# The last two graphs' layers in another order on TensorE, and their low halves formed by VectorE

### What does this kernel compute?

```python
def _gcn_layer(x, adj, W, b):
    support = jnp.einsum('bnf,fh->bnh', x, W)
    return jnp.einsum('bnm,bmh->bnh', adj, support) + b
x = jax.nn.relu(_gcn_layer(batch_graph, adj, W1, b1))
x = jax.nn.relu(_gcn_layer(x, adj, W2, b2))
out = _gcn_layer(x, adj, W3, b3)
...
x = x + _L1_gnn_ref(_layernorm(x, axis=-1), adj, ...)
```

### Which lines change?

TensorE does `support(0, LAST)` ahead of `aggregate(2, PENULT)`, and `aggregate(1, LAST)` ahead of `support(2, PENULT)`. For layers 1 and 2 of LAST the copy to `aT` by ScalarE and the subtraction by GpSimd are gone: ScalarE writes `aT_hi` alone, and VectorE subtracts it from bank 7. ScalarE's order of work is otherwise as it was.

```diff
@@ GpSimd
             add_b3(LAST)
             split_agg(2, PENULT)
-            split_agg(1, LAST)
-            split_agg(2, LAST)
@@ ScalarE
+            def hi_last(l):
+                act.wait_ge(sem(f"agg{l}_done"), B)
+                act.wait_ge(sem(f"sup{l}_done"), B - 1)
+                nc.scalar.copy(aT_hi[l][:, :], bank[7][:, 0:D]).then_inc(sem(f"aT{l}_kept"), 1)
...
             hi_agg(0, LAST, keep=False)
             hi_agg(2, PENULT)
             relu(0, LAST)
-            hi_agg(1, LAST)
+            hi_last(1)
             relu(1, LAST)
-            hi_agg(2, LAST)
+            hi_last(2)
@@ VectorE
+            def low_last(l):
+                dve.wait_ge(sem(f"aT{l}_kept"), B)
+                dve.wait_ge(sem(f"sup{l}_done"), B - 1)
+                nc.vector.tensor_tensor(aT_lo[l][:, :], bank[7][:, 0:D], aT_hi[l][:, :].bitcast(F32),
+                                        ALU.subtract).then_inc(sem(f"aT{l}_split"), 1)
...
             low_agg(LAST)
+            low_last(1)
             finish(PENULT)
+            low_last(2)
             finish(LAST)
@@ TensorE
-            def aggregate(l, g):
-
-                if l == 0:
+            def aggregate(l, g, after=None):
+
+                if after is not None:
+                    pe.wait_ge(sem(f"hid{l - 1}_ready"), g.n + 1)
+                    pe.wait_ge(sem(after[0]), after[1])
+                elif l == 0:
...
             support(1, PENULT)
             aggregate(0, LAST)
-            aggregate(2, PENULT)
             support(0, LAST)
+            aggregate(2, PENULT, after=("aT0_split", B))
+            aggregate(1, LAST, after=("aT2_kept", B - 1))
             support(2, PENULT)
-            aggregate(1, LAST)
             support(1, LAST)
             aggregate(2, LAST)
             support(2, LAST)
```

### What does the profiler show before the change?

One profiled execution on the slowest core, in us unless ns is written; L12 is line 12 of the kernel. 1 busy time (PEld: TensorE's weight loads), 2 busy tenths in 40 slices (PEclk: granted clock), 3 DMA queues, 4 the chain that ended last, 5 costly groups with the idle time before them and its releaser, 6 DMA issues.

```text
span 1184.5 us, 28326 instructions
## 1 busy us (share of the span) xinstructions
PE 1119.9 (95%) x7123; PEld 983.4 (83%) x7123; DVE 899.8 (76%) x2584; ACT 574.4 (48%) x1571; POOL 634.9 (54%) x960
## 2 busy tenths in 40 slices
PE   3889995999999979999999999999999999999996
PEld 2666674788888879999999998888888888888885
DVE  6687774888888875777777765888888888888882
ACT  2566663334334456767677673433343333433332
POOL 3353331366666555777767662455555555555432
PEclk8999997999999999999999999999999999999996
DMA  6556654122222216666666652122221222212100
GB/s 168 173 192 216 218 171 162 30 74 73 69 73 73 90 49 203 198 217 218 218 217 198 220 172 77 43 69 69 73 69 62 69 69 73 69 62 69 51 21 20
DMA packets 129952, 137.83 MB, mean 116 GB/s; under 512 B 15773, under 2 KB 121721, under 8 KB 129913
## 3 DMA queue, kind: packets, MB, share of 16 engines
q1 hardware_dynamic: 126840, 128.99, 34.7%
q0 software_dynamic: 3072, 8.39, 2.0%
HBM read 98.02 MB, written 39.32 MB: 116 GB/s over the span
## 4 chain that ended last, share of the span: by engine, by line
PE 74%; DVE 10%; issue 8%; POOL 3%; ACT 2%; DMA 1%; DVEq 1%; SPq 0%; POOLq 0%; ACTq 0%
PE bank L88 20%; PE bank L89 19%; PE bank L90 19%; PE bank L1489 6%; PE bank L1404 2%; DVE msplit L1297 2%; PE bank L1506 2%; DVE msplit L1290 1%; PE bank L1390 1%; PE bank L1471 1%; PE bank L1444 1%; DVE xn L342 1%; DVE even L1192 1%; POOL rstd L335 1%; PE bank L1433 1%
## 5 line engine op out<-in xcount | busy, mean ns | idle before, releaser
L88 PE MATMUL bank<-wsplit,xT_lo 128*128 128x512 f32 x512 | 209.2, 409 | 1.4 <-ACT my L908 1.4
L599 POOL TENSOR_TENSOR aT_lo<-aT,aT_hi 128x256 fp32r<-128x256 f32 x128 | 96.1, 751 | 210.7 <-ACT aT L829 210.7
L89 PE MATMUL bank<-wsplit,xT_hi 128*128 128x512 f32 x512 | 203.2, 397 | 0.0
L90 PE MATMUL bank<-wsplit,xT_hi 128*128 128x512 f32 x512 | 202.2, 395 | 0.0
L824 ACT CAST aT_hi<-bank 128x256 fp32r<-128x256 f32 x192 | 71.5, 373 | 227.6 <-PE bank L1489 226.9
L680 POOL TENSOR_TENSOR h_lo<-hf,h_hi 128x512 fp32r<-128x512 f32 x92 | 159.4, 1759 | 34.6 <-ACT hf L903 34.2
L1192 DVE SCALAR_TENSOR_TENSOR even<-bank,gw,even 128x256 f32<-128x256 f32 x320 | 153.7, 480 | 9.0 <-PE bank L90 2.7
L90 PEld LDWEIGHTS bank<-wsplit,xT_hi 128*128 128x128 f32 x512 | 96.4, 188 | 23.8
L88 PE MATMUL bank<-mT_hi,msplit 128*128 128x256 f32 x368 | 106.5, 289 | 6.5 <-issue 4.6
L88 PE MATMUL bank<-gnn_hi,aT_lo 128*128 128x256 f32 x384 | 110.5, 288 | 1.6 <-POOL aT_lo L599 1.5
L90 PE MATMUL bank<-gnn_hi,aT_hi 128*128 128x256 f32 x384 | 109.3, 285 | 0.0
(11 more groups left out here) (193 smaller groups left out, 3221.0 us busy)
## 6 DMA issues: line engine op xcount, KB each, us to landing
wraw<-in_L_ffn_w_dram SPq DMA_DIRECT2D x46, 1024.0 KB, 5.4
kept<-st SPq DMA_DIRECT2D x64, 192.0 KB, 1.9
xa<-in_x_dram SPq DMA_DIRECT2D x64, 128.0 KB, 2.1
vin<-kept SPq DMA_DIRECT2D x64, 128.0 KB, 2.1
xin<-in_x_dram SPq DMA_DIRECT2D x64, 128.0 KB, 2.2
out_dram<-xo SPq DMA_DIRECT2D x64, 128.0 KB
routed_x<-zeros SPq DMA_DIRECT2D x23, 256.0 KB, 2.2
mx<-routed_x SPq DMA_DIRECT2D x23, 256.0 KB, 2.7
```

Of the source, the lines that this page charges most:

```text
L88: pe.matmul(out, lhs_lo, rhs_hi, start=first, stop=False)
L89: pe.matmul(out, lhs_hi, rhs_lo, start=False, stop=False)
L90: return pe.matmul(out, lhs_hi, rhs_hi, start=False, stop=last)
L599: nc.gpsimd.tensor_tensor(aT_lo[l][:, :], aT[l][:, :], aT_hi[l][:, :].bitcast(F32), ALU.subtract).then_inc(sem(f"aT{l}_split"), 1)
```

### How fast was the old version?

| what | value |
| --- | --- |
| time, median of 3 runs | 1185.19 us (1184.21 to 1188.05) |
| the profiled execution: its time, its span | 1186.65 us, 1184.5 us |
| TensorE (PE) busy | 1119.9 us, 95% of the span |
| VectorE (DVE) busy | 899.8 us, 76% |
| ScalarE (ACT) busy | 574.4 us, 48% |
| GpSimd (POOL) busy | 634.9 us, 54% |
| granted TensorE clock, most slices; the last of 40 | 0.9 or more; 0.6 |

### Did it help?

The edit hardly moved the run time (-0.23%).

| | median of 19 runs | span of the profiled execution |
| --- | --- | --- |
| before | 1185.66 us | 1184.5 us |
| after | 1183.07 us | 1181.7 us |

The ratio is 0.9977, with a 95% interval of 0.9970 to 0.9984: 2.7 us less (1.9 to 3.6); the two medians differ by 2.6. The direction was the one forecast and the time lies in the range, but the gain is twice the 1.3 us of the sum.

A forecast was written before the change was run, and what follows sets the result against it. The prediction took the ending, the last 18 of 1184.5 us, as bound by hand-offs around TensorE. Gains of 0.7 us by support(1, LAST) and 0.55 us at the second split made about 1.3 us: 1183.9 us, 8 in 10 between 1182.2 and 1186.4.

The forecast's parts named there:

- the sum: Last 18 us: 0.55 us and 0.7 us earlier starts plus a second 0.55 us, about 1.3 us less in all.
- the store behind the last VectorE addition: End of the kernel: the store following VectorE's final addition was claimed to stay as it was.
- The hand-offs: Bank splits for layers 1 and 2 of LAST: VectorE replacing GpSimd takes 0.55 us less at each.
- The order: TensorE's new order: aggregate(1, LAST) starts 0.5 us earlier; support(1, LAST) could start near 1173.15 instead of 1173.88, 0.7 us.
- the hidden split: Layer 1 split of LAST: support(2, PENULT), some 1.3 us, fills TensorE's wait for it.
- The clock: TensorE's clock in the last slice, 0.6, expected to stay low; coming back would give some 2 us more.
- The strongest way to slower: Relu slips behind two more ScalarE passes, the order costs 1.45 us, splits give back less: about 1186.4 us.
- its filler: TensorE work of 1.45 us that the new order would cost instead of hiding, if the relu slips far.

### Why was the prediction right in direction and half the size?

The forecast was 1.3 us less, 1183.9 us, between 1182.2 and 1186.4; measured were 2.7 us less by the ratio (interval 1.9 to 3.6), 1183.07 us. That the time lay in the range is in part the range's width, which holds the 1185.66 us of the kernel before as well. The forecast also started from a median of three runs, 1185.19 us; taken off 1185.66, the same sum would have said 1184.4.

**The main cause.** The change gained in two places. First, the chain of hand-offs from VectorE's last normalisation to its last addition is shorter: 15.80 us before and 13.41 us in the profile of the change. Of these 2.39 us, 0.74 is TensorE's clock, which came back there; in two profiles where it stayed low, as it had before, the same TensorE program took 14.15 us, 1.65 less than before. Second, the stretch from that addition to the end of the span is 1.2 us shorter (3.8 to 2.6 us), because GpSimd has no late work any more. Each engine ends with a drain in the kernel's closing block, and all wait for the last. GpSimd's closing drain takes 6.1 us and ends 5.3 us behind its last instruction; before, that instruction was the subtraction for layer 2 of the last graph, which ended at 1178.92 us, so that the drain ended at 1184.2 us, 1.2 us after SyncE had seen the last store land. Adding to the changed kernel three GpSimd subtractions that nobody waits for, at that place, took the whole gain back (ratio 1.0009 to before, interval 1.0000 to 1.0018, against 0.9984 for the change beside it), and lengthened the stretch behind the last addition to 5.8 us; one such subtraction a few us earlier cost nothing (0.9971).

**The step that failed.** The sum said that the store behind the last VectorE addition stays as it was, and took the end of that chain for the end of the kernel. The store did stay as it was, but it wasn't what the end hung on: the part behind the addition, put at nothing, gave 1.2 us. The page's chain of work couldn't show this, since it was followed back from the last VectorE addition; the 3.8 us behind that addition, read off as the span's end less the start of its last row, was the sign that was passed over, and the rows of the sequencers in the closing block name the engine.

**The hand-offs.** The forecast was 0.55 us less for each of the two. That was right, and slightly small: TensorE's wait for the low half fell from 1.54 to 0.92 us, 0.62 less. With the splits alone moved to VectorE, and TensorE in its old order, the chain was 1.29 us shorter, the end 1.3 us, and the kernel 2.5 us faster (ratio 0.9979). GpSimd's subtraction of 0.72 us and ScalarE's copy ahead of it are gone; VectorE's takes 0.42 us, reading the bank. The Trainium skill, "GPSIMD Engine Reference", section 4.1 Engine selection, says that GpSimd has no port to PSUM, the memory that the banks are in; in the traces every GpSimd split reads the copy `aT` and none a bank, and no run here tried it otherwise.

**The order.** It was put at 0.5 us up to aggregate(1, LAST), and at 0.7 us with the hidden split up to support(1, LAST). With the order alone changed, and both last splits left to ScalarE's copy and GpSimd, the chain was 0.43 us shorter and the time was unchanged (1.0000, 0.9991 to 1.0009). With the whole change, and measured from the last normalisation, aggregate(1, LAST) started 0.49 us earlier (6.43 to 5.94 us) and support(1, LAST) 0.78 us (9.02 to 8.24 us), or 0.87 us (8.15) with one late GpSimd subtraction added, where the clock fell a little later. It followed the work ahead of it without a gap, so that its first product took 0.42 us where it took 0.58 before, which the sum didn't have. These 0.87 and 0.16 us, with 0.62 for the second hand-off, make the 1.65 us of the chain, for which the sum had 1.3.

**The clock.** The forecast was that TensorE's clock, once fallen, stays low, and that its return would give some 2 us, for which it gave no working. The clock did return, but for layer 2 of LAST alone, and not always: in three executions with the new order and VectorE's splits it rose during aggregate(2, LAST) and the chain took 13.4 us, in two others, with the same TensorE program, it stayed low and the chain took 14.15 us. So it is worth 0.74 us where it happens. The measured gain doesn't need it: 1.65 and 1.2 us make 2.9, inside the interval.

**The strongest way to slower.** It was that the relu slips behind two more ScalarE passes, so that the order costs its filler instead of hiding it. The relu did slip, by 0.52 us (4.97 to 5.49 us behind the last normalisation), and aggregate(1, LAST) waited 1.0 us for it; but support(2, PENULT) was moved behind the aggregate and filled the split's wait whole.

### What carries over to other kernels?

The kernel before ended when the last of all engines had closed, and not with the last store. To see that in another kernel, read for each engine its last instruction and its closing drain, and compare the span's end with the last row of the chain. Where GpSimd's closing drain ends 5 us behind its last instruction, as here, work that it does late is on the path even if nobody waits for its result; the same work done a few us earlier cost nothing. Differences of a few us at the end of a long kernel are measured from a common row near the end; in these executions the start of the ending itself lay anywhere between 1164.86 and 1168.37 us.

### What did the runs show of the hardware that was not expected?

- GpSimd's drain in the closing block took 6082 to 6096 ns in all eight profiles, beginning with its last instruction. It was there whether that instruction was the split's subtraction or an added one, early or late. In the profile before, the drains of the closing block on the other engines took 7 to 1687 ns. Not every drain of GpSimd is like that: the kernel also drains all engines at the end of two earlier phases (L294), and there GpSimd's drain ended within 0.1 us of its last instruction, at 22.9 and 183.2 us, as these rows of the kernel before show:

```profile
L294 POOLq DRAIN  x2: 541/2114/3687, 19.2 to 182.6; - x2
```

```profile
22.59 0.22 POOL L574 TENSOR_TENSOR gate_split<-gate_raw,gate_split 128x20 fp32r<-128x20 f32 x1
...
182.54 0.56 POOL L335 TENSOR_TENSOR rstd<-veps,minus_half 128x1 f32<-128x1 f32 x1
```

  So the 5.3 us belong to the closing one; what GpSimd does in them was not tried.
- Whether TensorE's clock came back differed between executions of one TensorE program. Busy time by stretch in the profile after (the stretch, its length, the busy time and count of PE, PEld, DVE, ACT and POOL, the granted clock, the DMA share, GB/s; 0.50 of the clock is 1.2 GHz, 1.00 is 2.4):

```profile
1172.00:1174.00 2.00, 2.00 (x11) 2.00 (x11) 0.42 (x1) 0.37 (x1) 0.10 (x1) 0.50 0.00 0
1174.00:1176.00 2.00, 1.65 (x8) 1.35 (x7) 0.42 (x1) 0.32 (x1) 0.00 (x0) 0.50 0.19 66
1176.00:1177.00 1.00, 0.88 (x4) 0.87 (x4) 0.00 (x0) 0.07 (x1) 0.00 (x0) 0.55 0.00 0
1177.00:1178.00 1.00, 0.18 (x2) 0.00 (x0) 0.38 (x1) 0.37 (x1) 0.00 (x0) 1.00 0.00 0
```

and in the kernel with one late subtraction, where the same work lies 2 us later:

```profile
1174.00:1176.00 2.00, 2.00 (x11) 2.00 (x11) 0.42 (x1) 0.37 (x1) 0.14 (x1) 0.50 0.00 0
1176.00:1177.00 1.00, 1.00 (x6) 1.00 (x6) 0.42 (x1) 0.00 (x0) 0.00 (x0) 0.50 0.00 0
1177.00:1178.00 1.00, 0.68 (x4) 0.38 (x2) 0.00 (x0) 0.29 (x1) 0.00 (x0) 0.50 0.38 131
1178.00:1179.00 1.00, 0.85 (x4) 0.85 (x4) 0.00 (x0) 0.10 (x1) 0.00 (x0) 0.50 0.00 0
```

TensorE was without a gap for 4 us, from aggregate(1, LAST) to the end of support(1, LAST), in both; in the first the clock rose between 1176 and 1177, in the second it didn't. The five executions differ in one more thing: where the clock came back, it had fallen while aggregate(0, LAST) still ran, which then took 0.81, 1.00 and 1.04 us; in the two where it stayed low it fell only behind that aggregate, which took 0.71 us. No run tests this, so what decides stays open.
